# Splitting B into three bf16 parts on GpSimd, with a new job order, in a two-direction Mamba audio tower

**Profiler page.** How to read it: one execution, slowest core, us unless ns; L and a number is a source line. 1 busy time by engine, 2 the same in 40 slices (tenths; PEclk the granted TensorE clock), 3 DMA queues, 4 the chain that set the end, 5 groups by cost and what they waited for, 6 DMA issues and landing times.

```text
span 3477.0 us, 53162 instructions
## 1 busy us (share of the span) xinstructions
PE 2952.8 (85%) x18432; PEld 2224.8 (64%) x18432; DVE 3042.4 (88%) x2456; ACT 3106.2 (89%) x5825; POOL 2824.1 (81%) x1701
## 2 busy tenths in 40 slices
PE   5888888888888888888888888888888888888885
PEld 3666666666666666666666666666666666666664
DVE  3889889889889888898898898899898988888986
ACT  4989999999989999999999998999999999999984
POOL 2788888888888888788788888888887888888886
PEclk9999999999999999999999999999999999999998
DMA  2222222222222222222222222222222222222221
GB/s 72 89 72 92 86 86 85 81 83 91 86 86 85 78 91 86 81 88 83 82 86 86 86 91 73 91 85 86 87 89 74 91 86 85 85 81 83 87 81 48
DMA packets 102319, 290.59 MB, mean 84 GB/s; under 512 B 11387, under 2 KB 36262, under 8 KB 102054
## 3 DMA queue, kind: packets, MB, share of 16 engines
q1 hardware_dynamic: 102054, 287.19, 25.4%
HBM read 276.91 MB, written 10.24 MB: 83 GB/s over the span
## 4 chain that ended last, share of the span: by engine, by line
ACT 33%; PE 31%; DVE 20%; issue 14%; POOL 1%; DVEq 0%; SPq 0%; DMA 0%; ACTq 0%; POOLq 0%
ACT da L697 13%; DVE hc L941 10%; PE g_ps L329 8%; DVE g_ps L928 8%; ACT w L643 7%; PE y_ps L329 5%; ACT L684 5%; PE m_ps L362 3%; PE m_ps L413 3%; PE m_ps L371 3%; PE m_ps L329 3%; PE m_ps L429 2%; PE m_ps L391 2%; DVE stats L914 2%; ACT s L667 1%
## 5 line engine op out<-in xcount | busy, mean ns | idle before, releaser
L834 POOL TENSOR_TENSOR hc<-hc,c_all 128x1000 f32<-128x1000 f32 x1024 | 2350.3, 2313 | 522.3 <-DVE hc L941 508.4
L941 DVE TENSOR_TENSOR_SCAN hc<-da,g_ps 128x1012 f32<-128x1012 f32 x1024 | 2274.6, 2253 | 91.4 <-ACT da L697 18.9
L697 ACT ACTIVATE da<-delta,a_neg 128x498 f32<-128x498 f32 x2048 | 1332.9, 700 | 9.0 <-DVE hc L941 7.3
L329 PEld LDWEIGHTS y_ps<-ident,hc 128*125 128x125 f32 x8192 | 1027.7, 190 | 238.8 <-issue 164.3
L329 PE MATMUL y_ps<-ident,hc 128*125 128x128 f32 x8192 | 1081.7, 275 | 2.2 <-POOL hc L834 2.2
L643 ACT ACTIVATE w<-ut,bt 125x256 f32<-125x256 f32 x2048 | 892.8, 497 | 2.9 <-ACT ut L630 0.4
L329 PE MATMUL g_ps<-ident,w 125*128 125x125 f32 x4096 | 547.3, 277 | 370.7 <-DVE hc L941 280.5
L329 PEld LDWEIGHTS g_ps<-ident,w 125*128 125x128 f32 x4096 | 443.9, 142 | 427.1 <-DVE hc L941 326.1
L928 DVE TENSOR_TENSOR g_ps<-u,g_ps 128x1000 f32<-128x1000 f32 x512 | 608.2, 1188 | 80.6 <-PE g_ps L455 80.3
L362 PE MATMUL m_ps<-zt,convw 128*128 128x500 f32 x1024 | 475.6, 587 | 0.7 <-ACT zt L573 0.7
L362 PEld LDWEIGHTS m_ps<-zt,convw 128*128 128x128 f32 x1024 | 190.5, 191 | 148.7 <-issue 121.9
(11 more groups left out here) (62 smaller groups left out, 2314.5 us busy)
## 6 DMA issues: line engine op xcount, KB each, us to landing
c_all<-c_rows SPq DMA_DIRECT2D x512, 500.0 KB, 3.6
xin<-x_t SPq DMA_DIRECT2D x32, 375.0 KB, 3.5
out<-out_sb SPq DMA_DIRECT2D x32, 250.0 KB
c_rows<-dbl SPq DMA_DIRECT2D x64, 31.2 KB, 1.6
c_all<-f_conv_w SPq DMA_DIRECT2D x1, 512.0 KB
c_all<-b_conv_w SPq DMA_DIRECT2D x1, 512.0 KB
hc<-f_in_w SPq DMA_DIRECT2D x1, 128.0 KB
inw<-f_in_w SPq DMA_DIRECT2D x1, 128.0 KB
```

Of the source, the lines that this page charges most:

```text
L329: return pe.matmul(dst, src, ident[0:rows, 0:rows], start=first, stop=last, is_transpose=True, skip_group_check=True)
L697: op = act.activation(states(da[n % RING])[j].rearrange("p (s t) -> p s t", s=SC)[:, :, 1:T], steps, ACT.Exp, scale=a_neg[:, p % 2, db, 2 ...
L834: pool.tensor_tensor(hc, hc, c_all[:, pair % CRING], ALU.mult).then_inc(hc_ready, 1)
L941: dve.tensor_tensor_scan(h[n % HRING][:, 0:UC], da[n % RING][:], g_ps[n % 2][:, 0:UC], 0.0, ALU.mult, ALU.add).then_inc(scanned, 1)
```

**Starting point.**

| what | value |
|---|---|
| median of 3 runs | 3478.18 us (3476.75 to 3483.45) |
| the profiled execution | 3478.78 us, span 3477.0 us |
| busy: ACT | 3106.2 us (89%) |
| busy: DVE | 3042.4 us (88%) |
| busy: PE | 2952.8 us (85%) |
| busy: POOL | 2824.1 us (81%) |
| TensorE clock granted | 0.981 of 2.4 GHz over the span |

**Reference program.**

```python
xz = einsum('bld,ed->ble', x, in_proj);  xi, z = split(xz)
xc = silu(causal_conv4(xi) + conv_b)
dt, B, C = split(xc @ x_proj.T, [8, 24])
delta = softplus(dt @ dt_w.T + dt_b)
h_t = exp(delta_t * A) * h_(t-1) + delta_t * xc_t * B_t      # per channel (256) and state (16)
y = sum_n(h * C) + xc * D;   y = y * silu(z);   out = y @ out_proj.T
# both directions, then (f + b) / 2 + x, layer norm, residual, layer norm
```

**Patch.**

`parts` is now made by POOL from `dbl`, the copy of the projected rows in SBUF: four instructions (`split_high` at k = 7, `split_low` at k = 8), each waiting for the one before through a semaphore. The matmuls of `split`, ACT's three bf16 copies and the constant `minus` are gone. `fill_g` waits for `parts_ready` in place of a job.

The steps are redrawn: `dt_proj` moves from 9 to 6 and softplus from 9 to 7; `y_back` from 6 and 8 to 8 and 9; `gated` from 7 and 9 to 10 and 11; `make_u` from 11 and 12 to 9 and 10; `turn_u` from 13 and 14 to 12 and 13. `turn` goes from k = 10 to 13 of the even phase; the output projection from 11 and 14 of the even phase to 15 of the even and 4 of the odd one; in the odd phase the chunk's end goes to `add_z` 6, `statistics` 7, `power` 8, `norm_q` 9, `residual` 10, `statistics` 12, `power` 13, `norm_out` 15, store 15. ACT's `make_w` for pairs 6 and 7 is spread a little differently. The job order is now made from the steps.

```diff
-CONV, GATES, XPROJ, BT, SPLIT1, Y0, SPLIT2, Y1, DT, U0, U1, UT0, UT1 = 0, 4, 5, 6, 6, 6, 7, 8, 9, 11, 12, 13, 14
-TURN, TAIL0, TAIL1, TOKENS = 10, 11, 14, 15
-STATS_Z, POW_Z, NORM_Z = 1, 3, 8
-ADD_Z, STATS_Q, POW_Q, NORM_Q = 0, 1, 3, 5
-RESIDUAL, STATS_OUT, POW_OUT, NORM_OUT, STORE = 6, 8, 9, 11, 12
+CONV, GATES, XPROJ, DT, SOFTPLUS, BT, Y0, Y1, U0, U1, UT0, UT1, PARTS, GATED0, GATED1 = 0, 4, 5, 6, 7, 6, 8, 9, 9, 10, 12, 13, 7, 10, 11
+TURN, TAIL0, TAIL1, TOKENS = (0, 13), (0, 15), (1, 4), (1, 15)
+STATS_Z, POW_Z, NORM_Z = (0, 1), (0, 3), (0, 8)
+ADD_Z, STATS_Q, POW_Q, NORM_Q = (1, 6), (1, 7), (1, 8), (1, 9)
+RESIDUAL, STATS_OUT, POW_OUT, NORM_OUT, STORE = (1, 10), (1, 12), (1, 13), (1, 15), (1, 15)
-W_ACT = {..., 6: [(6, 3), (7, 3), (8, 2)], 7: [(10, 2), (11, 3), (12, 3)]}
+W_ACT = {..., 6: [(6, 3), (7, 1), (8, 2), (9, 2)], 7: [(9, 2), (10, 2), (11, 2), (12, 2)]}
...
             def xproj(p):                                   # ACT
-                act.activation(dbl[:], m[0:XR, 0:TC], ACT.Copy)
-                act.activation(parts[p % 2][:], m[0:K2, 0:TC],
-                               ACT.Copy).then_inc(drained[bank_of("xproj", p, 0)], 1)
-            def split(p, n): ...                            # ACT, and the one of PE
+                act.activation(dbl[:], m[0:XR, 0:TC], ACT.Copy).then_inc(drained[bank_of("xproj", p, 0)], 1)
...
+            def split_high(p):                              # POOL
+                wait_drained(pool, "xproj", p, 0)
+                if p > 1:
+                    pool.wait_ge(b_filled, UNITS * (p - 1))
+                pool.tensor_copy(parts[p % 2][:], dbl[0:K2, :]).then_inc(part_step, 1)
+                pool.wait_ge(part_step, 3 * p + 1)
+                pool.tensor_tensor(rest[0:64, :], dbl[0:64, :], parts[p % 2][0:64, :],
+                                   ALU.subtract).then_inc(part_step, 1)
+
+            def split_low(p):
+                pool.wait_ge(part_step, 3 * p + 2)
+                pool.tensor_copy(parts[p % 2][0:64, :], rest[0:64, :]).then_inc(part_step, 1)
+                pool.wait_ge(part_step, 3 * p + 3)
+                pool.tensor_tensor(parts[p % 2][0:32, :], rest[0:32, :], parts[p % 2][0:32, :],
+                                   ALU.subtract).then_inc(parts_ready, 1)
```

More of the change, by code:

```diff
@@ L96, in front_jobs @@
 def front_jobs(m):
[L100 to L103, removed]
+    return [(CONV + 1, ("conv", m, 0)), (CONV + 3, ("conv", m, 1)), (GATES, ("gate", m, 0)), (GATES, ("gate", m, 1)),
+            (XPROJ, ("xproj", m, 0)), (BT, ("bt", m, 0)), (DT, ("dt", m, 0)), (DT, ("dt", m, 1))]
 def all_jobs():
-    early, ends = front_jobs(0)
-    jobs = [("tokens", 0, 0), ("turn", 0, 0)] + early + ends + [("tokens", 1, 0)]
+    jobs = [("tokens", 0, 0), ("turn", 0, 0)] + [j for _, j in front_jobs(0)]
+    jobs += [("ut", 0, 0), ("ut", 0, 1), ("tokens", 1, 0)]
     for m in range(PHASES):
         i, d = divmod(m, 2)
[L112 to L118, removed]
+        steps = front_jobs(m + 1) if m + 1 < PHASES else []
+        steps += [(Y0, ("y", m - 1, 0)), (Y1, ("y", m - 1, 1))] if m > 0 else []
+        steps += [(UT0, ("ut", m + 1, 0)), (UT1, ("ut", m + 1, 1))] if m + 1 < PHASES else []
+        steps += [(TURN[1], ("turn", i + 1, 0))] if TURN[0] == d and i + 1 < NCH else []
+        steps += [(TAIL0[1], ("tail", i - 1, 0))] if TAIL0[0] == d and i > 0 else []
+        steps += [(TAIL1[1], ("tail", i - 1, 1))] if TAIL1[0] == d and i > 0 else []
+        steps += [(TOKENS[1], ("tokens", i + 2, 0))] if TOKENS[0] == d and i + 2 < NCH else []
+        jobs += [j for _, j in sorted(steps, key=lambda s: s[0])]
     return jobs + [("y", PHASES - 1, 0), ("y", PHASES - 1, 1), ("tail", NCH - 1, 0), ("tail", NCH - 1, 1)]
@@ L188, in audio_tower_kernel @@
         parts = [sb(f"parts{j}", [K2, TC], BF16) for j in range(2)]
+        rest = sb("rest", [64, TC])
         c_all = sb("c_all", [128, CRING, 2, TC])
@@ L220, in audio_tower_kernel @@
         u_ready = sem("u_ready")
+        part_step = sem("part_step")
+        parts_ready = sem("parts_ready")
         w_act = sem("w_act")
@@ L303, in _ @@
                 for k in range(UNITS):
-                    if k == STORE and d == 1 and i > 0:
+                    if i > 0 and (d, k) == STORE:
                         store(i - 1)
@@ L310, in _ @@
                         spread_c(pair)
-                    if k == UNITS - 1 and d == 1 and i + 3 < NCH:
+                    if (d, k) == TOKENS and i + 3 < NCH:
                         fetch(i + 3)
@@ L491, in _ @@
                 i, d = divmod(m, 2)
-                front, more = m + 1 < PHASES, d == 0 and i + 1 < NCH
+                front = m + 1 < PHASES
                 for k in range(UNITS):
@@ L506, in _ @@
                             turn_b(m + 1)
-                        if k == SPLIT1:
-                            split(m + 1, 1)
+                        if k == DT:
+                            dt_proj(m + 1, 0)
+                            dt_proj(m + 1, 1)
                     if m > 0 and k == Y0:
                         y_back(m - 1, 0)
[L511 to L514, removed]
                     if m > 0 and k == Y1:
                         y_back(m - 1, 1)
[L517 to L524, removed]
                     if front:
@@ L529, in _ @@
                             turn_u(m + 1, 1)
-                    if d == 0 and i > 0 and k == TAIL1:
+                    if i + 1 < NCH and (d, k) == TURN:
+                        turn(i + 1)
+                    if i > 0 and (d, k) == TAIL0:
+                        out_proj(i - 1, 0)
+                    if i > 0 and (d, k) == TAIL1:
                         out_proj(i - 1, 1)
-                    if d == 1 and i + 2 < NCH and k == TOKENS:
+                    if i + 2 < NCH and (d, k) == TOKENS:
                         tokens(i + 2)
@@ L598, in xproj @@
                     act.wait_ge(c_written, 16 * p)
-                if p > 1:
-                    act.wait_ge(b_filled, UNITS * (p - 1))
+                    act.wait_ge(parts_ready, p)
                 m = bank("xproj", p, 0)
-                act.activation(dbl[:], m[0:XR, 0:TC], ACT.Copy)
-                act.activation(parts[p % 2][:], m[0:K2, 0:TC],
-                               ACT.Copy).then_inc(drained[bank_of("xproj", p, 0)], 1)
-            def split(p, n):
-                m = bank("split", p, n)
-                act.activation(parts[p % 2][:], m[0:K2, 0:TC], ACT.Copy).then_inc(drained[bank_of("split", p, n)], 1)
+                act.activation(dbl[:], m[0:XR, 0:TC], ACT.Copy).then_inc(drained[bank_of("xproj", p, 0)], 1)
             def softplus(p, db):
@@ L730, in _ @@
                         decay(n + DA_AHEAD)
-                    if m > 0 and k in (LAG - 1, LAG):
-                        yt_copy(m - 1, k - LAG + 1)
+                    if m > 0 and k in YT:
+                        yt_copy(m - 1, YT.index(k))
                     if front:
@@ L751, in _ @@
                             load_set(EXP_SET)
-                    if more and k == NORM_Z:
+                    if i + 1 < NCH and (d, k) == NORM_Z:
                         norm_z(i + 1)
[L754 to L757, removed]
                     if front:
@@ L762, in _ @@
                             ut_copy(m + 1, 1)
-                    if d == 0 and i > 0 and k == TAIL1:
+                    if i + 1 < NCH and (d, k) == TURN:
+                        zt_copy(i + 1)
+                    if i > 0 and (d, k) == TAIL0:
+                        out_half(i - 1, 0)
+                    if i > 0 and (d, k) == TAIL1:
                         out_half(i - 1, 1)
@@ L766, in _ @@
                         make_w(*op)
-                    if d == 1 and i + 2 < NCH and k == TOKENS:
+                    if i + 2 < NCH and (d, k) == TOKENS:
                         tokens(i + 2)
[L769 to L773, removed]
+                    if i > 0 and (d, k) == NORM_Q:
+                        norm_q(i - 1)
+                    if i > 0 and (d, k) == NORM_OUT:
+                        norm_out(i - 1)
             yt_copy(PHASES - 1, 0)
@@ L865, in _ @@
                         make_w(*op)
+                    if front and k == PARTS:
+                        split_high(m + 1)
+                    if front and k == PARTS + 1:
+                        split_low(m + 1)
                     if front and k == U0:
@@ L962, in _ @@
                 i, d = divmod(m, 2)
-                more = d == 0 and i + 1 < NCH
                 for k in range(UNITS):
                     n = UNITS * m + k
-                    if m > 0 and k in (Y0 + 1, Y1 + 1):
-                        gated(m - 1, 0 if k == Y0 + 1 else 1)
+                    if m > 0 and k in (GATED0, GATED1):
+                        gated(m - 1, 0 if k == GATED0 else 1)
                     if (k // 2) not in TURNED:
@@ L970, in _ @@
                     scan(n)
-                    if more and k == STATS_Z:
+                    if i + 1 < NCH and (d, k) == STATS_Z:
```

50 lines of the change are left out of this document (18 added, 32 removed).

**After the run.** Run time went down by 3.4%.

The changed kernel takes 3360.59 us (median of 4, 3359.67 to 3362.39), the one before 3478.74 us (median of 4) beside it: ratio 0.966, interval [0.9646, 0.9674]. Forecast were 3352 us in a range of 3275 to 3440. The profiled execution took 3360.5 us, its span is 3358.7 us.

A forecast was written before the change was run, and what follows sets the result against it. DVE was taken to bound the kernel, held 8.8 us a chunk. 105.7 - 8.8 + 1.7 + 2.3 + 0.9 = 101.8 us a chunk; 121 us over 31 chunks plus 5.8 for phase 0 gave 3352 us, range 3275 to 3440.

The forecast's parts named there:

- What bounds: DVE is the engine to follow: it works or hands over for 96.9 us of each 105.7 us chunk, held 8.8.
- What goes: All 215 us of DVE's waits before `gated`, and those before `times_b` and the scan, go: 8.8 us a chunk.
- The margins I gave: Between `y_back` of k = 8 and DVE reaching `gated`: 2.3 us in odd phases, about 1 us in even ones.
- P: POOL's time for the parts, two casts and two subtractions with hand-overs: 4.2 us a phase, bounds 3.2 and 5.2.
- (a): Odd phase, k = 4: the output projection's second part delays the fill of unit 6, holding DVE 1.7 us.
- (b): Odd phase's chunk end: POOL finishes the residual late, so DVE is held 2.3 us in `statistics` behind scan 12.
- (c): PE's list: 0.5 us at k = 14 or 15 of even phases, 0.2 at k = 8 in each phase, sum 0.9.
- The sum: A chunk of 101.8 us, 3.9 less; times 31 is 121, with 5.8 for phase 0 127 us: 3352 us.
- Both new holds are covered: Rival: DVE's two new holds vanish, chunk 97.8 us, time 3228 us; chance 0.18 together with one hold gone.
- the case of only one: Rival: only one of DVE's two new holds vanishes, about 3290 us; chance 0.18 together with both gone.
- POOL takes over: Rival: casts or subtractions with bf16 run much slower on POOL, chunk 108 us, 3544 us at 8.5 us a phase; chance 0.09.
- The hold before `gated` stays: Rival: ACT reaches softplus later, so part of DVE's hold before `gated` remains; 3433 us at 4 us delay; chance 0.16.

The follow-up runs named there:

- `parts_only`: The kernel before with the parts made by POOL at k = 7 and 8, split jobs gone, all other steps as before: 3388.0 us, ratio 0.9737.
- `extra_even`: The changed kernel with two more POOL instructions in `split_low` of even phases only, result not used: 3364.1 us, ratio 0.9672.
- `half_tail`: The changed kernel with 8 of 16 matmuls in the output projection's second part (k = 4), backward direction left out: 3335.7 us, ratio 0.9592.
- `extra_odd`: The changed kernel with two more POOL instructions in `split_low` of odd phases only, result not used: 3446.1 us, ratio 0.9899.
- `u1_late`: The changed kernel with the second `make_u` at k = 11 instead of 10 and the second `turn_u` at 14 instead of 13: 3349.2 us, ratio 0.9627.
- `no_subtract`: The changed kernel with subtractions on 4 of 500 columns and the second cast from `dbl`, lower parts of B left out: 3315.1 us, ratio 0.953.
- `w_early`: The changed kernel with ACT's last two `make_w` of pair 7 moved from k = 12 to 10 and 11: 3336.0 us, ratio 0.9591.
- `best_w4`: The changed kernel with pair 7's `make_w` by k = 11, projection's second part at 5, second `make_u` 11, `turn_u` 14, pair 4's last `make_w` 5: 3344.3 us.
- `steps_only`: The changed kernel with its redrawn steps, but the parts made by PE and ACT as before: 3684.0 us, ratio 1.0577.

**Why the prediction was right.**

- **What bounds.** DVE's waits as the measure held: its work did not change, and 8.8 - 5.5 = 3.3 us a chunk fewer waits, with 0.2 us less work, account for the 3.57 us.
- **What goes.** All 215 us before `gated`. The forecast put this down to the new steps and held the removed jobs of PE and ACT to be worth nothing beyond that; `parts_only` shows that leaving the `split` jobs out of the order takes 120 of these us away with the steps of before. The margins I gave, 2.3 us (odd) and about 1 us (even), were 2.7 and 1.5: `y_back` ended at 1667.7 and 1719.6, `gated` began at 1670.36 and 1721.05.
- **P.** 3.6 instead of 4.2 us; 0.14 us less in each cast, 0.12 in each subtraction. POOL's busy time rose to 3029 us and not to 3090: P is shorter, and the rows of neighbouring instructions overlap a little, so their sum is more than the busy time. ACT's fell to 3016 us and not to 2996, also by such overlaps. The sentence from the Trainium skill (GPSIMD Engine Reference, Engine selection), with one-input work roughly at line rate, would have given 4.0, an estimate, and was nearer. Its rule against elementwise work on this engine holds for the instruction (a subtraction of 500 columns 1.13 us, VectorE's product in `gated` 0.65) and says nothing of the kernel: in even phases such work is nearly free (`extra_even`, 4 us), in odd ones it costs its full length and more (86 us for 64).
- **(a) the fill of unit 6.** 1.7 forecast, 2.1 measured. From `gates` to `add_up` PE needs 3.76 us (1652.55 to 1656.31) where I had 1.70 + 1.75: the projection waits about 0.24 us for its bank, which ACT has read out at 1654.35, and takes 1.82. `half_tail` shows that PE's work is the cause.
- **(b) the residual.** Chain from the end of scan 6: 21.9 forecast, 21.1 measured (1661.48 to 1682.59), DVE's side 19.6 and 19.3; hold 2.3 forecast, 1.8 measured. `extra_odd`, `u1_late` and `no_subtract` move it by what the chain changes.
- **(c) the small ones.** 0.9 forecast, 1.55 measured. This term was mis-sized and mis-explained: k = 14 and 15 came for the most part from ACT's `make_w`, which `w_early` shows, and a part of the whole from matmuls at half the clock, of which I had said nothing: in 8 even phases DVE is held over 0.5 us at k = 8, and in just these `add_up` ahead of the fill took 1.78 to 1.92 us, in the other 23 it took 1.14.
- **The sum.** Forecast a chunk of 101.8, measured 102.15 us. (a) and (c) were too small by 1.1 us a chunk, and (b) and DVE's own work too large by 0.7. That is 10 us over the 31 chunks, of which 2 came back outside them: the prologue and phase 0 became 10.6 us shorter, where the forecast had 5.8 and an unchanged prologue, and the end 2.8 us longer. So the time itself, 8 us off, is nearer than its terms, and in part by luck.
- **The rivals.** "Both new holds are covered" fell, and the case of only one too: both stand, with 2.1 and 1.8 us a chunk. "POOL takes over" fell: P is far from 7.4. "The hold before `gated` stays" fell. Of the two halves by themselves the forecast said nothing, and my expectation for the steps alone was wrong in its sign (3300 to 3330 us, measured 3684): the shared bank, which I had followed for `y_back`, I had not followed for the second `dt_proj`.

**What to carry to other kernels.**

When engines all stand at 85 to 90%, follow the one whose gaps are few and large, and price each moved instruction by who stands behind it in the queue; the same 2.0 us cost 86 or 4 us here. A chain of buffers handed on in order (two PSUM banks here) couples edits: removing a user of a bank can be worth more than its work, and a new order that is good without it can be bad with it. After a change like this, undo its halves one at a time before adding their gains.

**What was not expected of the hardware.**

TensorE's clock went between its two levels, 2.4 and 1.2 GHz, for stretches of a few microseconds, and differently for kernels with nearly the same matmuls. The mean granted clock was 0.991 for the parts alone, 0.981 before, 0.962 after, 0.937 with the extra work in odd phases, 0.938 for `best_w4` and 0.925 for the steps alone. In `steps_only` the drop follows 2.75 us in which PE did nothing; in phase 31 of `best_w4` PE had been busy for 21.95 of 22.30 us before and waited 0.38 us, and in odd phases 5 to 13 the same wait stands at the same place and `add_up` is not, or hardly, slowed. Eight transposes take 1.04 us at the one level and 2.07 us at the other, and where a fill without slack follows, the difference is DVE's. That the drops carry most of the loss in `best_w4` was read from one trace, early phases against late ones; what releases them was not tried and stays open.
